# A one-core graph network kernel: x of the first two node blocks loaded apart, a shorter comparison table, eight places for gathered k rows, and GpSimd's constants ahead of the means

## The chip, the cores and the metric

The kernel runs on one core of one Trainium2 chip. The metric is device time in microseconds (us), the median of three runs. Before the change it is 1129.07 us (1128.46 to 1130.51). The profile is of one other execution of the same program, of 1127.15 us.

## What is computed

A layer of a graph network over 6250 nodes and 106250 edges, 256 wide, in float32. The edges come sorted by `dst`.

```
h  = relu(layernorm(x))                       # 6250 x 256
eq = h @ Wq + bq ;  ek = h @ Wk + bk          # per node
e  = edge_attr @ We + be                      # per edge, 106250 x 256
m  = relu(eq[dst] + ek[src] + e)
ft = segment_sum(m, dst)                      # back to nodes
out = x + ft @ Wr + br
```

## The kernel before, in words

The program is written by engine: each engine has its own list of instructions in an order fixed by hand, and semaphores join the lists. It has two stages.

**The node stage** handles x in 50 blocks of 128 nodes, two blocks to a pair, 25 pairs. `load_x` (L379, on SyncE's queue) loads x in six parts (`NORM_PARTS`, L49); the first part is four blocks in one transfer. For each block VectorE takes row statistics (`row_statistics`, L994), GpSimd makes the mean (`mean`, L595) and the variance (`variance`, L603) of a whole part, and ScalarE the square root (`deviation`, L740). ScalarE, GpSimd or VectorE subtract the mean and clip (`centre`, L752; `pool_centre`, L634; `vector_centre`, L1013); TensorE turns the result (`turn_h`, L1373), ScalarE and VectorE split it into a high and a low half (`h_hi`, L760; `h_lo`, L1024), TensorE multiplies by Wk (`k_product`, L1384), and ScalarE scales and copies the product (`copy_k`, L766), which SyncE stores as `k_table` in HBM. On ScalarE `deviation(0)` stands between the first four `centre` and the first `h_hi` (L811 to L816). On VectorE the low half of Wk, `w_lo` (L1102), stands right behind the statistics of the first four blocks (L1099 to L1103).

GpSimd's list begins with constants (L583 to L593), the longest of them `window_cols`, an iota of 131 times 48 columns (`PASSES` times `WIN`), then the means. Further constants (`later_constants`, L624) stand in its loop over pairs at i = 16 (L678), between two groups of the gathers `gather_x` (L650), which fetch the x rows of the first 512 edges; `pool_centre(20)` follows them.

**The edge stage** handles 208 groups of 512 edges, four groups to a body, 52 bodies. For each group GpSimd issues four indirect DMAs (`gather`, L701, L714), each of which fetches 128 rows of `k_table` into the ring `k_rows`, one place per group and four places. SyncE loads the edge features and a window of 48 rows of the q table. TensorE forms the edge product in PSUM (`edge_product`, L1441), VectorE adds the gathered rows (`add_rows`, L1172), ScalarE and VectorE split the message (`message_high`, L861; `message_low`, L1188), and TensorE sums it over nodes with a 0/1 matrix `send`, which VectorE makes by comparing the destination numbers with `window_cols` (`make_send`, L1162). The list of VectorE for a group is `add_rows`, `make_send`, `add_sum`, `edge_low`, `message_low` (`steps`, L1251).

Two waits tie GpSimd and VectorE together. A gather of group n waits until the rows of group n - 4 have been added (the ring), and `add_rows` of group n waits until GpSimd has written the descriptors of group n + 1 (`s_wrote`, L1178, `LEAD` = 2):

```python
after(pool, s_pre, n - 4)                                  # L709, in gather
dve.wait_ge(s_wrote, TILES * (n + LEAD))                   # L1178, in add_rows
```

Bodies 0 to 49 are written out; body 50 is a loop and body 51 stands behind it, both with registers for the group's number. There the offsets of a gather come from `idx`, a copy that ScalarE makes three groups ahead (`copy_idx`, L798), and `make_send` takes its columns at a place that a register gives.

## Time and profile before

| | |
|---|---|
| median of three runs | 1129.07 us |
| the profiled execution | 1127.15 us, its span 1125.3 us |
| busy: TensorE, weight loads, VectorE, ScalarE, GpSimd | 1085.7, 1063.5, 952.0, 855.8, 843.3 us |
| granted TensorE clock | 0.998 of full speed |
| gathers of k rows, `src_idx` ones | 796, 764.1 us busy, 960 ns each |
| DMA | 308.88 MB, mean 274 GB/s |

The busy times of all five are near each other, so their shares alone don't tell which engine sets the pace; that is read from the chain of work that ended last and from who waits for whom. The times of a timeline run from the start of the span. The node stage lies before about 64 us, the edge stage behind it.

### The profile page before, as it was taken

To read this page: it belongs to the slowest core of one execution; us is meant where nothing else is said; L and a number is where in the kernel's file an instruction comes from. 1 tells how busy PE (TensorE), PEld (TensorE's weight loads), DVE (VectorE), ACT (ScalarE), POOL (GpSimd) and SP (SyncE) were. 2 spreads that over 40 slices of the span, in tenths; PEclk is the share of its full clock that TensorE was granted. 3 is DMA by queue.
4 is the path that set the end of the run, shared out by engine and by line. 5 is a ranking of instruction groups with operands and counts; after the bars stand their busy time and mean duration, and the time that the engine had idled before them with its cause. 6 is when DMAs were issued, how large, how long until landed. Compare 5 with 4: busy or idle time off the path is not lost.

```text
span 1125.3 us, 28375 instructions
## 1 busy us (share of the span) xinstructions
PE 1085.7 (96%) x9170; PEld 1063.5 (95%) x9170; DVE 952.0 (85%) x1425; ACT 855.8 (76%) x1373; POOL 843.3 (75%) x947
## 2 busy tenths in 40 slices
PE   8989999999999999999999999999999999999997
PEld 8989999999999999999999999999999999998997
DVE  7878888888888888888888888888888888887886
ACT  7968877777777777777777778777787777876774
POOL 8877777777777777777777777777777777777773
PEclk9999999999999999999999999999999999999999
DMA  9889999999999999999999899999898998998882
GB/s 299 267 241 304 288 281 275 286 276 288 278 282 285 278 285 278 280 282 276 287 277 280 284 272 288 274 283 285 271 290 274 285 287 273 288 278 268 265 252 86
DMA packets 170744, 308.88 MB, mean 274 GB/s; under 512 B 30568, under 2 KB 116981, under 8 KB 170661
## 3 DMA queue, kind: packets, MB, share of 16 engines
q1 hardware_dynamic: 130212, 198.57, 53.4%
q0 software_dynamic: 39888, 108.97, 35.8%
q14 instruction: 69, 0.56, 0.1%
q10 hardware_dynamic: 560, 0.52, 0.1%
q8 instruction: 15, 0.25, 0.1%
HBM read 280.99 MB, written 26.95 MB: 274 GB/s over the span
## 4 chain that ended last, share of the span: by engine, by line
POOL 72%; issue 24%; PE 1%; DVE 1%; ACT 1%; DMA 1%; POOLq 0%; ACTq 0%; DVEq 0%; SPq 0%
POOL k_rows L714 69%; POOL hn L641 1%; PE p_sum L1360 0%; POOL window_cols L592 0%; DMA src_idx<-in_src_lanes 0%; POOL edge L654 0%; PE p_edge L1360 0%; ACT k_rows L784 0%; ACT hn L757 0%; PE p_sum L1476 0%; DVE stats L1002 0%; PE p_turn L1380 0%; DVE m_lo L1193 0%; DMA k_rows<-k_table,idx 0%; POOL norm L619 0%
## 5 line engine op out<-in xcount | busy, mean ns | idle before, releaser
L714 POOL DMA_INDIRECT k_rows<-k_table,src_idx x796 | 764.1, 960 | 242.8 <-issue 242.8
L1360 PE MATMUL p_edge<-we_hi,edge_hi 128*128 128x256 f32 x1662 | 471.7, 284 | 28.6 <-DVE m_lo L1193 27.3
L1360 PE MATMUL p_edge<-we_hi,edge_lo 128*128 128x256 f32 x1662 | 461.3, 278 | 0.0
L1360 PE MATMUL p_edge<-we_lo,edge_hi 128*128 128x256 f32 x1662 | 460.0, 277 | 0.0
L1184 DVE TENSOR_TENSOR p_edge<-p_edge,k_rows 128x1024 f32<-128x1024 f32 x208 | 256.1, 1231 | 153.5 <-DMA k_rows<-k_table,src_idx 112.8
L866 ACT ACTIVATE m_hi<-p_edge 128x1024 fp32r<-128x1024 f32 x208 | 213.8, 1028 | 204.6 <-DVE p_edge L1184 204.6
L1360 PEld LDWEIGHTS p_edge<-we_hi,edge_hi 128*128 128x128 f32 x1662 | 313.4, 189 | 46.6 <-ACT pick L858 21.4
L1360 PEld LDWEIGHTS p_edge<-we_lo,edge_hi 128*128 128x128 f32 x1662 | 314.3, 189 | 0.0
L1360 PEld LDWEIGHTS p_edge<-we_hi,edge_lo 128*128 128x128 f32 x1662 | 312.1, 188 | 0.0
L1159 DVE TENSOR_TENSOR edge_lo<-edge,edge_hi 128x1024 fp32r<-128x1024 f32 x208 | 253.5, 1219 | 0.0
L1193 DVE SCALAR_TENSOR_TENSOR m_lo<-p_edge,m_hi 128x1024 fp32r<-128x1024 f32 x208 | 253.3, 1218 | 0.0
L1455 PE MATMUL p_edge<-q_win,pick 98*128 98x256 f32 x831 | 233.2, 281 | 0.0
L809 ACT ACTIVATE edge_hi<-edge 128x1024 fp32r<-128x1024 f32 x208 | 217.8, 1048 | 2.3 <-PE p_edge L1455 2.2
L1476 PE MATMUL p_sum<-m_hi,send 128*48 128x256 f32 x831 | 200.7, 278 | 0.6 <-DVE m_lo L1193 0.6
L1476 PE MATMUL p_sum<-m_lo,send 128*48 128x256 f32 x831 | 200.4, 278 | 0.0
L1455 PEld LDWEIGHTS p_edge<-q_win,pick 98*128 98x128 f32 x831 | 156.0, 188 | 0.0
L855 ACT ACTIVATE rel_g<-rel_row,lane_node 96x512 int16<-96x512 int16 x208 | 147.2, 708 | 4.5 <-DMA rel_row<-rel_table 4.5
L858 ACT ACTIVATE pick<-rel_g 96x512 fp32r<-96x512 int16 x208 | 131.6, 633 | 6.6
L873 ACT ACTIVATE sum_rows<-p_sum 48x256 f32<-48x256 f32 x208 | 77.3, 372 | 33.3 <-PE p_sum L1476 29.7
L1476 PEld LDWEIGHTS p_sum<-m_hi,send 128*48 128x48 f32 x831 | 101.2, 122 | 0.9 <-DVE m_lo L1193 0.9
L1476 PEld LDWEIGHTS p_sum<-m_lo,send 128*48 128x48 f32 x831 | 101.0, 121 | 0.0
L1465 PE MATMUL p_turn<-ident,sum_rows 128*128 128x128 f32 x416 | 79.4, 272 | 0.9 <-ACT sum_rows L873 0.9
(159 smaller groups left out, 1111.2 us busy)
## 6 DMA issues: line engine op xcount, KB each, us to landing
edge<-in_edges SPq DMA_DIRECT2D x208, 512.0 KB, 5.2
rel_row<-rel_table SPq DMA_DIRECT2D x208, 96.0 KB
q_win<-q_table SPq DMA_DIRECT2D x416, 48.0 KB
k_rows<-k_table,src_idx POOLq DMA_INDIRECT x796
q_table<-hn SPq DMA_DIRECT2D x46, 256.0 KB
pre<-in_x SPq DMA_DIRECT2D x55, 128.0 KB, 3.7
out_rows<-pre SPq DMA_DIRECT2D x55, 128.0 KB, 1.7
k_table<-k_rows SPq DMA_DIRECT2D x23, 256.0 KB, 3.5
```

Source lines behind the costliest of these rows:

```text
L714: nc.gpsimd.indirect_dma_start(out=k_rows[:, slot, j, :], out_offset=None, in_=k_table, in_offset=bass.IndirectOffsetOnAxis(ap=offsets, ax ...
L809: nc.scalar.activation(edge_hi[:, slot % 2], edge[:, slot], ACT.Copy).then_inc(s_ehi, 1)
L855: nc.scalar.activation(gap[:], rel_row[:, slot, :], ACT.Abs, scale=-1.0, bias=lane_node[:, bass.ds(ps, 1)]).then_inc(s_gap, 1)
L858: nc.scalar.activation(pick[0:2 * WIN, slot % 2, :], gap[:], ACT.Relu, bias=1.0, scale=-1.0)\
L866: nc.scalar.activation(m_hi[:, slot % 2, cols], p_edge[:, slot % 2, cols], ACT.Relu).then_inc(s_mhi, 1)
L1159: nc.vector.tensor_tensor(edge_lo[:, slot % 2], edge[:, slot], edge_hi[:, slot % 2].bitcast(F32), ALU.subtract).then_inc(s_elo, 1)
L1184: nc.vector.tensor_tensor(p_edge[:, slot % 2, cols], p_edge[:, slot % 2, cols], k_rows[:, slot].rearrange("p t d -> p (t d)")[:, cols], AL ...
L1193: nc.vector.scalar_tensor_tensor(m_lo[:, slot % 2, cols], p_edge[:, slot % 2, cols], 0.0, m_hi[:, slot % 2, cols].bitcast(F32), ALU.max, A ...
L1360: ins = nc.tensor.matmul(target, a(h), b[:, h, :], start=(start and h == 0 and n == 0), stop=(stop and h == HALVES - 1 and n == 2))
L1455: ins = nc.tensor.matmul(target, pick[:, slot % 2, tile], q_win[:, slot, :], start=False, stop=True)
L1465: ins = nc.tensor.transpose(p_turn[:, 0, h * LANES:(h + 1) * LANES], sum_rows[:, slot % 2, h * LANES:(h + 1) * LANES], ident[:])
L1476: ins = nc.tensor.matmul(p_sum[0:WIN, 0, 0:D], send[:, slot % 2, j, :], m[:, slot % 2, j * D:(j + 1) * D], start=(j == 0 and m is m_hi), s ...
```

## The change

- **x**: the first part of x comes as two transfers of two blocks (`s_x0`, `s_x[0]`). GpSimd has a new step `mean_of_first_pair`, for which ScalarE's first pair of `centre` waits; `mean(0)` then covers blocks 2 and 3 only.
- **Constants**: `window_cols` has 48 columns, in place of 6288; a new table `pass_start` of 131 numbers goes with it. `later_constants` stands ahead of the means and no longer at i = 16.
- **The ring**: `k_rows` has eight places, two bodies' worth; gather n waits for group n - 8. The memory comes from `window_cols`, from `rel_idx` (now the bytes of `dst_idx`) and from `bias_raw` (now part of `pre`). Since a place now depends on a body's parity, GpSimd's and VectorE's loops run over pairs of bodies: 48 bodies are written out, bodies 48 and 49 are the loop, 50 and 51 stand behind it, so that 16 groups in place of 8 go by registers and `idx`.
- **The comparison**: where the pass is a register (those 16 groups), `make_send` subtracts `pass_start` and compares in one instruction with three operands.

```diff
 STATIC_BODIES = BODIES - 2
+KRING = 2 * UNROLL
+K_STATIC = STATIC_BODIES - 2
-FIRST_IDX = STATIC_BODIES * UNROLL
+FIRST_IDX = K_STATIC * UNROLL
...
-        window_cols = sb("window_cols", [LANES, PASSES * WIN], I16)
+        window_cols = sb("window_cols", [LANES, WIN], I16)
+        pass_start = sb("pass_start", [LANES, PASSES], F32)
...
-        rel_idx = sb("rel_idx", [LANES, GROUPS, TILES], F32)
+        rel_idx = dst_idx[:].bitcast(F32)
...
-        k_rows = sb("k_rows", [LANES, 4, TILES, D], F32)
+        k_rows = sb("k_rows", [LANES, KRING, TILES, D], F32)
...
-            for c in range(5):
+            sp.dma_start(x_all[:, FIRST_Q:FIRST_Q + 2, :], x_blocks[FIRST_Q:FIRST_Q + 2].rearrange("b p d -> p b d"))\
+                .then_inc(s_x0, 16)
+            sp.dma_start(x_all[:, FIRST_Q + 2:FIRST_Q + 4, :],
+                         x_blocks[FIRST_Q + 2:FIRST_Q + 4].rearrange("b p d -> p b d")).then_inc(s_x[0], 16)
+            for c in range(1, 5):
                 load_x(c)
...
+            def mean_of_first_pair():
+
+                m = minus_mean[:, 0:2]
+                pool.wait_ge(s_stats, 2)
+                link(nc.gpsimd.tensor_tensor(m, stats[:, 0:2, 1], stats[:, 0:2, 4], ALU.add))
+                nc.gpsimd.tensor_scalar(m, m, -0.5, None, ALU.mult).then_inc(s_mean0, 1)
...
+            later_constants()
+            mean_of_first_pair()
             for part in range(3):
                 mean(part)
...
-                if i == 16:
-                    later_constants()
...
-                after(pool, s_pre, n - 4)
+                after(pool, s_pre, n - KRING)
...
-                        out=k_rows[:, slot, j, :], out_offset=None, in_=k_table,
+                        out=k_rows[:, place, j, :], out_offset=None, in_=k_table,
...
-                act.wait_ge(s_mean, max(p for p, f in enumerate(FIRST_PAIR) if f <= i) + 1)
+                if i == 0:
+                    act.wait_ge(s_mean0, 1)
+                else:
+                    act.wait_ge(s_mean, max(p for p, f in enumerate(FIRST_PAIR) if f <= i) + 1)
...
+                if isinstance(ps, int):
+                    nc.vector.tensor_tensor(send[:, slot % 2], rel, cols, ALU.is_equal).then_inc(s_send, 1)
+                else:
+                    nc.vector.scalar_tensor_tensor(send[:, slot % 2], rel, pass_start[:, bass.ds(ps, 1)], cols,
+                                                   ALU.subtract, ALU.is_equal).then_inc(s_send, 1)
```

How the lists change. First GpSimd's list at the program's start, before (`ft` is the memory in which x lies, `norm` holds means and variances, `lane_node` is a table of node numbers):

```order
L584 IOTA lane_node 96x131
L586 IOTA lane_id 96x1
L589 AFFINE_SELECT ident<-ident 128x128
L591 MEMSET ft 128x512
L592 IOTA window_cols 128x6288
L600 TENSOR_TENSOR norm<-stats 128x4
L601 TENSOR_SCALAR norm<-norm 128x4
L607 TENSOR_TENSOR norm<-stats 128x4
```

and now:

```order
L611 MEMSET ft 128x512
L612 IOTA window_cols 128x48
L614 IOTA pass_start 128x131
L654 MEMSET bias_lanes 128x128
L655 MEMSET br_rows 128x256
L658 MEMSET bias_lanes 1x128 x2
L660 IOTA win_f 128x208
L621 TENSOR_TENSOR norm<-stats 128x2
L622 TENSOR_SCALAR norm<-norm 128x2
L629 TENSOR_TENSOR norm<-stats 128x2
L630 TENSOR_SCALAR norm<-norm 128x2
L636 TENSOR_TENSOR norm<-stats 128x4
```

The long iota is gone, five constants from the middle of the node stage and one new one stand in its place, and the mean is made in two steps of two blocks. Second, GpSimd's list in the node stage where the constants stood (`edge<-in_x,src_idx` are the gathers of `gather_x`, `hn<-ft,norm` is `pool_centre`), before:

```order
L622 TENSOR_TENSOR norm<-norm 128x12
L654 DMA edge<-in_x,src_idx 128x256 x2
L625 MEMSET bias_lanes 128x128
L626 MEMSET br_rows 128x256
L629 MEMSET bias_lanes 1x128 x2
L631 IOTA win_f 128x208
L654 DMA edge<-in_x,src_idx 128x256
L641 TENSOR_SCALAR hn<-ft,norm 128x256
```

and now:

```order
L651 TENSOR_TENSOR norm<-norm 128x12
L685 DMA edge<-in_x,src_idx 128x256 x3
L670 TENSOR_SCALAR hn<-ft,norm 128x256
L648 TENSOR_TENSOR norm<-norm 128x10
L649 TENSOR_TENSOR norm<-norm 128x10
```

The last gather and `pool_centre` follow the second gather at once. Third, SyncE's queue at the start, before:

```order
L383 DMA ft<-in_x 128x4x256 x2
L383 DMA ft<-in_x 128x8x256
L383 DMA ft<-in_x 128x12x256 x2
L392 DMA bias_raw<-in_bq 1x256
L392 DMA bias_raw<-in_bk 1x256
```

and now:

```order
L405 DMA ft<-in_x 128x2x256
L407 DMA ft<-in_x 128x2x256
L399 DMA ft<-in_x 128x4x256
L399 DMA ft<-in_x 128x8x256
L399 DMA ft<-in_x 128x12x256 x2
```

One transfer of four blocks became two of two, so that everything behind it on this queue is issued one DMA later.

## Rows read from the trace of the kernel before

**Rows 1.** The page, chain that ended last: shares of the span by engine.

```profile
POOL 72%; issue 24%; PE 1%; DVE 1%; ACT 1%; DMA 1%; POOLq 0%; ACTq 0%; DVEq 0%; SPq 0%
```

**Rows 2.** Waits of POOL, 64 to 1112 us: who for whom, total us, times, longest.

```profile
POOL k_rows L714 <- issue: 252.0, 826, 0.6
POOL k_rows L714 <- ACT idx L801: 0.3, 1, 0.3
```

**Rows 3.** Groups by line, POOL, 64 to 130 and 130 to 1064 us: busy, mean ns, idle before.

```profile
L714 POOL DMA_INDIRECT k_rows<-k_table,src_idx x48 | 51.2, 1067 | 14.9 <-issue 14.9
...
L714 POOL DMA_INDIRECT k_rows<-k_table,src_idx x744 | 708.9, 953 | 226.7 <-issue 226.7
```

**Rows 4.** Timeline of POOL, first and last gather: start, us, instruction, idle before.

```profile
64.48 1.06 POOL L714 DMA_INDIRECT k_rows<-k_table,src_idx  x1 [0.60 <-issue]
...
1108.79 0.95 POOL L714 DMA_INDIRECT k_rows<-k_table,idx  x1 [0.30 <-issue]
```

**Rows 5.** Timeline of POOL and DVE in the edge stage, two groups far apart.

```profile
609.30 1.21 DVE L1159 TENSOR_TENSOR edge_lo<-edge,edge_hi 128x1024 fp32r<-128x1024 f32 x1
610.08 1.26 POOL L714 DMA_INDIRECT k_rows<-k_table,src_idx  x1 [0.30 <-issue]
...
1042.13 1.22 DVE L1159 TENSOR_TENSOR edge_lo<-edge,edge_hi 128x1024 fp32r<-128x1024 f32 x1
...
1043.33 0.95 POOL L714 DMA_INDIRECT k_rows<-k_table,src_idx  x1 [0.30 <-issue]
```

**Rows 6.** Timeline of all engines, the first 10 us.

```profile
2.02 5.37 POOL L592 IOTA window_cols<- 128x6288 int16 x1
5.46 0.63 ACT L750 ACTIVATE w_hi<-k_rows 128x512 fp32r<-128x512 f32 x1 [2.71 <-DMA k_rows<-in_Wk]
5.74 1.40 DVE L1002 BATCH_NORM_STATS2 stats<-ft 128x6 f32<-128x256 f32 x4 [3.14 <-DMA ft<-in_x]
7.06 0.67 DVE L1102 TENSOR_TENSOR w_lo<-k_rows,w_hi 128x512 fp32r<-128x512 f32 x1
7.37 0.43 POOL L600 TENSOR_TENSOR norm<-stats 128x4 f32<-128x4 f32 x1
7.88 0.24 POOL L601 TENSOR_SCALAR norm<-norm 128x4 f32<-128x4 f32 x1
9.81 0.20 POOL L600 TENSOR_TENSOR norm<-stats 128x4 f32<-128x4 f32 x1
9.88 0.60 ACT L764 ACTIVATE hT_hi<-p_turn 128x512 fp32r<-128x512 f32 x1
```

**Rows 7.** Timeline of SyncE's queue: the second and third of the five loads of x.

```profile
1.24 1.05 SPq L383 DMA_DIRECT2D ft<-in_x  x2
```

**Rows 8.** Timeline of POOL, 43 to 49 us.

```profile
43.53 0.95 POOL L654 DMA_INDIRECT edge<-in_x,src_idx  x1 [0.30 <-issue]
44.47 0.23 POOL L625 MEMSET bias_lanes<- 128x128 f32 x1
...
46.27 0.98 POOL L654 DMA_INDIRECT edge<-in_x,src_idx  x1 [0.17 <-issue]
47.30 1.18 POOL L641 TENSOR_SCALAR hn<-ft,norm 128x256 f32<-128x256 f32 x1
```

**Rows 9.** Timeline of PE's weight loads, 48 to 52 us.

```profile
48.53 0.42 PEld L1380 LDWEIGHTS p_turn<-ident,hn 128*128 128x128 f32 x4 [0.36 <-POOL hn L641]
51.02 0.42 PEld L1380 LDWEIGHTS p_turn<-ident,hn 128*128 128x128 f32 x4 [0.25 <-POOL hn L641]
```

**Rows 10.** By the tile idx: gathers with register offsets, and ScalarE's copies: min/median/max ns.

```profile
L714 POOL DMA_INDIRECT k_rows<-k_table,idx x31: 942/946/1000, 1071.1 to 1108.8; - x31
L801 ACT COPY idx<-src_idx x8: 178/180/193, 1064.6 to 1099.6; 128x4 int32<-128x4 int32 x4, 128x4 int32 x4
```

**Rows 11.** Timeline of DVE: an operation with three operands, and make_send in the looped body.

```profile
55.41 0.38 DVE L1050 SCALAR_TENSOR_TENSOR spans<-ranges,win_f 128x208 f32<-128x208 f32 x1
...
1087.14 0.35 DVE L1167 TENSOR_TENSOR send<-rel_idx,window_cols 128x192 fp32r x1
```

More of the change, by code:

```diff
@@ L278, in gnn_program @@
         s_win = [sem(f"q_window_loaded_{u}") for u in range(UNROLL)]
-        s_rows = [sem(f"k_rows_gathered_{u}") for u in range(UNROLL)]
+        s_rows = [sem(f"k_rows_gathered_{u}") for u in range(KRING)]
         s_go = sem("gathers_may_start")
@@ L354, in pairs_of_passes, with place_of, body_of @@
             return eng.value_load(more_passes[0:1, 0:1], min_val=0, max_val=PASSES - 1) * (BODIES // 2) + BODIES // 2
+        def place_of(it, u):
+            if isinstance(it, int):
+                return it % 2 * UNROLL + u, it // 2
+            pair, half = it
+            return half * UNROLL + u, pair
+        def body_of(it):
+            return it if isinstance(it, int) else it[0] * 2 + it[1]
         SPAN_STEPS = 2 * CHUNKS + 11
@@ L591, in _ @@
             nc.gpsimd.memset(x_all[:, NODE_BLOCKS:BLOCKS, :], 0.0).then_inc(s_unused, 1)
-            nc.gpsimd.iota(window_cols[:], pattern=[[1, PASSES * WIN]], base=0, channel_multiplier=0,
+            nc.gpsimd.iota(window_cols[:], pattern=[[1, WIN]], base=0, channel_multiplier=0,
                            allow_small_or_imprecise_dtypes=True).then_inc(s_later, 1)
+            nc.gpsimd.iota(pass_start[:], pattern=[[WIN, PASSES]], base=0, channel_multiplier=0,
+                           allow_small_or_imprecise_dtypes=True).then_inc(s_later, 1)
+            def mean_of_first_pair():
[3 more added lines that the diff above has]
+                nc.gpsimd.tensor_scalar(m, m, -0.5, None, ALU.mult).then_inc(s_mean0, 1)
             def mean(part):
-                blocks = slice(*NORM_PARTS[part])
-                m = norm_of(minus_mean, part)
+                blocks = slice(NORM_PARTS[part][0] if part > 0 else 2, NORM_PARTS[part][1])
+                m = minus_mean[:, blocks]
                 pool.wait_ge(s_stats, NORM_PARTS[part][1])
@@ L726, in _ @@
                 gather(0, u)
-            bodies = passes_of(pool)
-            for it in range(1, STATIC_BODIES):
+            pairs = pairs_of_passes(pool)
+            for it in range(1, K_STATIC):
                 for u in range(UNROLL):
                     gather(it, u)
-            with pool.Fori(STATIC_BODIES, bodies - 1) as it:
-                for u in range(UNROLL):
-                    gather(it, u)
+            with pool.Fori(K_STATIC // 2, pairs - 1) as pair:
+                for half in range(2):
+                    for u in range(UNROLL):
+                        gather((pair, half), u)
             for u in range(UNROLL):
-                gather(bodies - 1, u, LAST_TILES if u == UNROLL - 1 else TILES)
+                gather((pairs - 1, 0), u)
+            for u in range(UNROLL):
+                gather((pairs - 1, 1), u, LAST_TILES if u == UNROLL - 1 else TILES)
         @block.scalar
@@ L996, in row_statistics @@
                 for c, (first, end) in enumerate(NORM_PARTS):
-                    if k == first:
+                    if k == first and c == 0:
+                        dve.wait_ge(s_x0, 16)
+                    elif k == first:
                         if c == NODE_PARTS:
@@ L1182, in add_rows @@
                 else:
-                    dve.wait_ge(s_rows[slot], 16 * TILES * (body if slot > 0 else body - 1) + 16 * tiles)
+                    dve.wait_ge(s_rows[place], 16 * TILES * (turn if place > 0 else turn - 1) + 16 * tiles)
                 nc.vector.tensor_tensor(p_edge[:, slot % 2, cols], p_edge[:, slot % 2, cols],
-                                        k_rows[:, slot].rearrange("p t d -> p (t d)")[:, cols], ALU.add)\
+                                        k_rows[:, place].rearrange("p t d -> p (t d)")[:, cols], ALU.add)\
                     .then_inc(s_pre, 1)
@@ L1249, in output_bias_low, with steps @@
                                         br_high[BR_LO:BR_LO + 1, :].bitcast(F32), ALU.subtract).then_inc(s_blo, 1)
-            def steps(it, first=False, q=False):
+            def steps(at_it, first=False, q=False):
+                it = body_of(at_it)
                 for u in range(UNROLL):
@@ L1260, in steps @@
                         after(dve, s_flo, it)
-                    add_rows(it, u)
+                    add_rows(at_it, u)
                     make_send(it, u)
@@ L1298, in _ @@
             dve.wait_ge(s_prep, PREP_STEPS + 1)
-            bodies = passes_of(dve)
+            pairs = pairs_of_passes(dve)
             steps(0, first=True, q=True)
-            for it in range(1, STATIC_BODIES):
+            for it in range(1, K_STATIC):
                 steps(it, q=it < Q_BODIES)
-            with dve.Fori(STATIC_BODIES, bodies - 1) as it:
-                steps(it)
+            dve.wait_ge(s_cleared, CLEAR_BODIES + 1)
+            with dve.Fori(K_STATIC // 2, pairs - 1) as pair:
+                steps((pair, 0))
+                steps((pair, 1))
+            steps((pairs - 1, 0))
+            bodies = pairs * 2
             def tail_low(t):
@@ L1328, in last_steps @@
                 w0 = window_of(it, 0)
-                add_rows(it, 3, True)
+                add_rows((pairs - 1, 1), 3, True)
                 after(dve, s_flo, it)
```

28 lines of the change are left out of this document (16 added, 12 removed).

## The prediction

> **What bounds the kernel now.** I read the chain of work that ended last, then who waits for whom, then the groups by line, then the timeline of single stretches. The chain says which engine sets the end: 72% of it is GpSimd's work and 24% issue [rows 1]. The waits say whether GpSimd itself is held up: through the edge stage every gather but one has only "issue" before it, at most 0.6 us, and the one left waited 0.3 us for an index copy; no gather waits for VectorE [rows 2]. So GpSimd paces the edge stage by its own work. From the start of the first gather to the start of the last lie 1108.79 - 64.48 = 1044.31 us [rows 4], for 826 steps (796 + 31 gathers less one), 1.264 us a step, of which about 0.30 us is the gap before a gather and 0.95 the gather [rows 3, 5]. The profiled execution is 64.5 us of node stage, 1044.3 us of gathers and 16.5 us of tail, 1125.3 us of span, and about 1.9 us around it: 1127.15 us. That is 1.92 us under the median of the runs, 1129.07, so I work out a difference and take it off both.
>
> A gather is not always 0.95 us: the first 48 average 1067 ns, the next 744 average 953 ns [rows 3]. The timeline shows why: at 610.08 a gather begins while VectorE's `edge_lo`, 609.30 to 610.51, is running, overlaps it for 0.43 us and takes 1.26, 0.31 us more [rows 5]. At 1043.33 a gather begins 0.02 us before an `edge_lo` ends (1042.13 + 1.22 = 1043.35) and takes 0.95 [rows 5]. So a gather that starts under this operation waits for its end, and some 0.43 - 0.31 = 0.12 us of overlap is free. Since `add_rows` waits for GpSimd's descriptors, the two engines run in step, and the end of `edge_lo` falls on the start of a gather in group after group; whatever makes VectorE later ahead of `edge_lo` there makes gathers longer.
>
> **The ring of eight: 0.** It takes away a wait that no gather has [rows 2]. It could matter only if GpSimd had time to run ahead, and GpSimd is the slowest. Neither a gain nor a loss can come of a wait that is never the last; the four more places hold rows that aren't there yet.
>
> **16 groups by register in place of 8: 0, at most +0.5 us.** Gathers with register offsets have a median of 946 ns [rows 10], no more than the others. The eight extra copies of indices cost ScalarE 180 ns each [rows 10], three groups ahead of their use: the last one ran at 1099.6 for a group whose last gather began at 1108.79, the first thus at about 1106.3. `make_send` in those groups becomes a three-operand instruction. None such is in the trace at this place; the nearest, over 208 columns, takes 0.38 us, and `make_send` over 192 takes 0.35 [rows 11]. So it may be 0.03 us longer, which lies inside the free 0.12 us; if all of it were passed on, 16 x 0.03 = 0.5 us. I take 0.
>
> **The start: -0.3 us, between -0.6 and 0.** The iota of 5.37 us ends at 7.39, the statistics of four blocks at 7.14 [rows 6], so it looks as if it held the mean up by a quarter of a microsecond. It didn't: the mean's first operation, 0.43 us long where the same at 9.81 takes 0.20, ends at 7.80, just after `w_lo` ends at 7.06 + 0.67 = 7.73 [rows 6]. Without the iota it would have started earlier and still waited for `w_lo`, like a gather for `edge_lo`. What remains is how much sooner `w_lo` ends. It stands behind the statistics of all four blocks. The 256 KB of Wk, issued at the same time as x, let ScalarE go on at 5.46, the 512 KB of x let VectorE go on at 5.74 [rows 6]; a half of x is a transfer of Wk's size, so I let its first statistics start at 5.46. Four then end at about 5.46 + 1.40 = 6.86 and `w_lo` at 7.46, 0.27 us sooner. The ends: if the second half comes one issue later (0.52 us, half of a row for two issues [rows 7]), at 6.26, its two end at 6.96 and the gain is 0.2; if the first half comes a whole microsecond sooner, the second half at 5.74 sets it: 5.74 + 0.70 = 6.44, a gain of 0.6; if something else is late, 0. Pair 0's own `centre` gains over a microsecond, but the path does not: ScalarE's `deviation(0)`, ahead of its first `h_hi` at 9.88 [rows 6], needs the variance of all four blocks, and that comes behind `mean(0)`, which `w_lo` still holds.
>
> Here the Trainium skill speaks against the change: its page "SBUF — State Buffer", section "Who interferes with whom", says that a VectorE instruction with two SBUF inputs contends with a GpSimd instruction that reads SBUF, and that whoever is later blocks fully. By that rule the step gives the 0.3 us above; without it, `mean(0)` would follow the statistics at once and the step would give about 1.0. The trace agrees with the rule (0.43 us for 0.2), except that gathers get 0.12 us of overlap free. The Trainium skill's page "DMA: Bandwidth & Descriptors", section "Anatomy of one DMA — SWDGE (gpsimd) path", has 2.0 us plus bytes over 436 GB/s for a transfer that GpSimd issues; if that held on SyncE's queue too, half of x would land 0.6 us sooner (an estimate from that page), and the step would give its full 0.6.
>
> The added work: two small operations of GpSimd, at most the 0.75 us from 7.37 to 8.12 that the mean of four blocks took [rows 6], in the time in which `mean(0)` waits for `w_lo` anyway; then `pass_start` (131 of the 6288 columns, about 0.1 us of the 5.37) and the moved constants, 46.27 - 0.17 - 44.47 = 1.63 us [rows 8], between 2.0 and about 3.9, before any x is there. Without that cover they would delay the first mean one for one. On SyncE every later load of x is issued 0.5 us later; one that now lands after VectorE is ready for it is the next to be late, at a price of at most those 0.5 us, within the range.
>
> **The constants' old place: -0.6 us, between -1.5 and 0.** Between the second and the last gather of x rows stood five constants: the last began at 46.27, and now follows the one before at 43.53 + 0.95 + 0.30 = 44.78, 1.49 us sooner [rows 8]. `pool_centre(20)` at 47.30 moves with it. TensorE waited for GpSimd's `hn` twice just behind, 0.36 and 0.25 us [rows 9]: 0.61 us that goes. I take this, since every pair passes through TensorE and it can gain no more than it waited; the rest of the 1.49 is slack that GpSimd gets. The lower end is 0, if ScalarE, which copies every product, binds in TensorE's stead; the upper 1.49, if everything behind followed GpSimd.
>
> **Sum.** 0 + 0 - 0.3 - 0.6 = -0.9 us: the profiled execution becomes about 1126.2, the median 1128.2. That is 0.08%, below the 0.2% (2.26 us) that a measurement of this kernel can tell from no change.
>
> **The rivals.**
> Faster: both terms at their full size, 0.6 + 1.5 = 2.1 us, and luck in the first 48 gathers, which lose 48 x (1.067 - 0.953) = 5.5 us to overlaps with VectorE; there the two engines are not yet in step, and a shift of tenths can spare or add several. With a fifth to a half of that spared, 3.2 to 4.9 us: 1124.2 to 1125.9. For it: GpSimd is on the chain. Against it: TensorE's waits add up to 0.61.
> No gain at all: the start stays bound by `w_lo` or by x, and ScalarE takes TensorE's place: 1129.1.
> Slower: the three-operand `make_send` is much longer in the looped bodies. Place: 16 groups, ahead of `edge_lo`. Price: beyond about 0.1 us each tenth costs 16 x 0.1 = 1.6 us, as gathers wait for the end of `edge_lo`. It decides from 0.1 + (2.26 + 0.9) / 16 = 0.3 us longer, 0.65 in all; at 0.4 it gives 1128.2 + 16 x 0.3 = 1133. Against it: 0.38 us for more columns [rows 11].
> The ring does not do what it says, as argued; that is part of the forecast and costs nothing.
>
> **How the numbers follow.** Forecast, a gain of 0.2 to 2.2 us: 0.58. No gain, or a little loss: 0.14, also within 0.2%. Faster by more than 2.26: 0.20. Slower by more, the long `make_send` or more overlaps in the first gathers: 0.08. So faster 0.20, same 0.72, slower 0.08. The three runs before spread from 0.6 under to 1.4 over their median. The range takes in the first part of the faster case and the spread above no gain: 1125.5 to 1130.3.
>
> **What would show it.** Right: the first statistics near 5.4, `w_lo` ending near 7.4, the first `h_hi` near 9.6; no long wait of TensorE for `hn` near 48; the first gather near 63.6 and the last 1044 us later; no change in the mean of the later gathers. Wrong: a first gather before 62.5 or after 64.5, a distance from first to last gather that is off by over 2 us, or `send` of over 0.45 us with longer gathers behind it in the last 16 groups.

## The result, and the profile after

Over 22 runs of each the median went from 1129.85 to 1127.62 us: ratio 0.9979, 95% interval 0.9972 to 0.9985, that is 1.7 to 3.2 us off, 2.4 by the ratio. A second comparison gave 0.9976 (0.9966 to 0.9986). So the change helps, by just about the 0.2% that one measurement can tell from no change; the forecast was 0.9 us, to 1128.2 within a range of 1125.5 to 1130.3. The measured gain is thus about two and a half times the forecast one. That 1127.62 lies as near to 1128.2 as it does is in part luck: the forecast started from 1129.07, the median of three runs, and over 22 runs the kernel before stands 0.8 us higher.

The two profiled executions, 1127.15 us before and 1127.28 after, hardly differ. That of before was a favourable one, 2.7 us below the median of the 22 runs, that of after 0.3 below its own. What one trace shows of a difference of 2 us in 1128 must therefore be taken stretch by stretch, and over several traces.

The chain of waits on the page of the changed kernel, and the first and the last gather in GpSimd's timeline (start, us, instruction, idle before), which answer to [rows 1, 4]:

```profile
POOL 67%; issue 23%; PE 4%; DMA 2%; DVE 2%; ACT 1%; POOLq 0%; SPq 0%; DVEq 0%; ACTq 0%
```

```profile
62.99 1.07 POOL L744 DMA_INDIRECT k_rows<-k_table,src_idx  x1 [0.60 <-issue]
...
1108.90 0.95 POOL L744 DMA_INDIRECT k_rows<-k_table,idx  x1 [0.30 <-issue]
```

The first gather starts 1.49 us sooner. From it to the last are 1045.91 us, 1.60 more than in the trace of before. GpSimd still paces the edge stage, as the groups of its gathers (64 to 130 us, then two kinds from 130 to 1064; busy, mean ns, idle before) and its waits (total us, times, longest) show:

```profile
L744 POOL DMA_INDIRECT k_rows<-k_table,src_idx x50 | 52.7, 1054 | 15.5 <-issue 15.5
...
L744 POOL DMA_INDIRECT k_rows<-k_table,src_idx x715 | 681.7, 953 | 218.0 <-issue 218.0
L744 POOL DMA_INDIRECT k_rows<-k_table,idx x27 | 27.2, 1006 | 8.2 <-issue 7.6 <-ACT idx L837 0.6
```

```profile
POOL k_rows L744 <- issue: 250.9, 822, 0.6
POOL k_rows L744 <- ACT idx L837: 1.5, 5, 0.3
```

Against [rows 2, 3] nothing has moved: 953 ns again, and a wait for an index copy is 0.3 us, as long as the gap it replaces. The 1006 ns of the new register gathers come from two long ones that meet `edge_lo` (1.73 us at 1031.88, 1.50 at 1052.95).

The start, which answers to [rows 6]:

```profile
4.45 0.75 DVE L1042 BATCH_NORM_STATS2 stats<-ft 128x6 f32<-128x256 f32 x2 [1.85 <-DMA ft<-in_x]
4.79 0.63 ACT L783 ACTIVATE w_hi<-k_rows 128x512 fp32r<-128x512 f32 x1 [2.03 <-DMA k_rows<-in_Wk]
...
5.53 0.75 DVE L1042 BATCH_NORM_STATS2 stats<-ft 128x6 f32<-128x256 f32 x2 [0.33 <-DMA ft<-in_x]
...
6.20 0.67 DVE L1142 TENSOR_TENSOR w_lo<-k_rows,w_hi 128x512 fp32r<-128x512 f32 x1
6.36 0.56 POOL L629 TENSOR_TENSOR norm<-stats 128x2 f32<-128x2 f32 x1 [0.54 <-DVE stats L1042]
...
9.00 0.58 ACT L800 ACTIVATE hT_hi<-p_turn 128x512 fp32r<-128x512 f32 x1
...
14.54 1.08 DVE L1042 BATCH_NORM_STATS2 stats<-ft 128x6 f32<-128x256 f32 x3 [0.36 <-DMA ft<-in_x]
```

Two blocks of x are there at 4.45 (all four were at 5.74), Wk at 4.79 (5.46). The mean of blocks 2 and 3 starts at 6.36 and ends at 6.92, just after `w_lo` at 6.87. The first `h_hi` comes 0.88 us sooner, and at 14.54 VectorE waits for a load of x (0.36 us) for which it did not wait before.

The old place of the constants. GpSimd's last two gathers of x and `pool_centre(20)`, which answer to [rows 8], then VectorE's statistics of these rows in the changed kernel:

```profile
42.84 0.97 POOL L685 DMA_INDIRECT edge<-in_x,src_idx  x1 [0.30 <-issue]
44.11 1.07 POOL L685 DMA_INDIRECT edge<-in_x,src_idx  x1 [0.30 <-issue]
45.21 1.18 POOL L670 TENSOR_SCALAR hn<-ft,norm 128x256 f32<-128x256 f32 x1
```

```profile
49.66 1.40 DVE L1042 BATCH_NORM_STATS2 stats<-edge 128x6 f32<-128x256 f32 x4
```

and the same statistics in the kernel before, a row that I had not read:

```profile
51.48 1.41 DVE L1002 BATCH_NORM_STATS2 stats<-edge 128x6 f32<-128x256 f32 x4 [0.93 <-DMA edge<-in_x,src_idx]
```

In the changed kernel TensorE's two weight loads there wait for nothing [rows 9], and VectorE does not wait for the gathered rows either.

`send`, by its tile (min, median, max ns), where [rows 11] gave the bound:

```profile
L1210 DVE TENSOR_TENSOR send<-dst_idx,window_cols x192: 341/348/418, 76.9 to 1036.2; 128x192 fp32r<-128x192 f32 x192
L1212 DVE SCALAR_TENSOR_TENSOR send<-dst_idx,pass_start,window_cols x16: 406/409/411, 1041.3 to 1115.8; 128x192 fp32r<-128x192 int16 x8, 128x192 fp32r<-128x192 f32 x8
```

Three operands cost 0.06 us more, inside the 0.12 us that are free.

### The profile page after: what moved, and what is told of

The parts are those of the page before. It is cut to its first block, busy times and chain, and to the rows that moved or that the text cites. A ratio compares the mean times of both kernels' runs of the same rounds, so it can differ in the third digit from the quotient of the medians.

```text
span 1125.7 us, 28447 instructions
## 1 busy us (share of the span) xinstructions
PE 1084.4 (96%) x9170; PEld 1061.7 (94%) x9170; DVE 952.6 (85%) x1425; ACT 856.6 (76%) x1381; POOL 840.1 (75%) x950
## 4 chain that ended last, share of the span: by engine, by line
POOL 67%; issue 23%; PE 4%; DMA 2%; DVE 2%; ACT 1%; POOLq 0%; SPq 0%; DVEq 0%; ACTq 0%
POOL k_rows L744 67%; PE p_sum L1409 2%; DMA k_rows<-k_table,idx 1%; PE p_edge L1409 1%; DMA k_table<-k_rows 1%; PE p_turn L1429 1%; PE p_sum L1525 0%; DVE m_lo L1237 0%; DMA ft<-in_x 0%; DVE stats L1042 0%; DVE p_edge L1228 0%; DVE edge_lo L1199 0%; ACT k_rows L820 0%; ACT hn L793 0%; ACT sum_rows L909 0%
## 5 line engine op out<-in xcount | busy, mean ns | idle before, releaser
L744 POOL DMA_INDIRECT k_rows<-k_table,src_idx x764 | 733.4, 960 | 233.3 <-issue 233.3
```

The source lines that it names most:

```text
L744: nc.gpsimd.indirect_dma_start(out=k_rows[:, place, j, :], out_offset=None, in_=k_table, in_offset=bass.IndirectOffsetOnAxis(ap=offsets, a ...
```

## Experiments

Twelve runs, in the order in which they ran. Each ratio is to the kernel before on the same chip; e6 and e7 are single runs and have none. The landmarks of their traces stand together here (us). "Tenth", "twelfth" and "last" are the starts of ScalarE's rows of that number that the timeline names `hT_hi`; "wait" is what VectorE's statistics of the gathered x waited for their data; "stretch" is from the first gather to the last; "sum" is the busy time of the 827 gathers that each trace has, by the groups.

| kernel | tenth | twelfth | wait | last | first gather | stretch | sum | profiled execution |
|---|---|---|---|---|---|---|---|---|
| before | 43.28 | 51.72 | 0.93 | 63.81 | 64.48 | 1044.31 | 793.6 | 1127.15 |
| before again (e8) | 42.84 | 51.41 | 2.30 | 64.57 | 65.25 | 1045.88 | 795.0 | 1129.48 |
| e5 short iota | 42.73 | 50.55 | 0 | 62.43 | 64.15 | 1043.06 | 792.3 | 1125.78 |
| after | 42.59 | 50.38 | 0 | 62.32 | 62.99 | 1045.91 | 795.0 | 1127.28 |
| after again (e11) | 42.93 | 50.68 | 0 | 62.61 | 63.28 | 1045.67 | 794.9 | 1127.38 |
| e1 x in one | 43.04 | 50.78 | 0 | 62.71 | 63.39 | 1047.40 | 796.5 | 1129.15 |
| e2 constants back | 42.67 | 51.11 | 0.87 | 63.14 | 63.82 | 1046.52 | 795.6 | 1128.82 |
| e3 wait as four | 42.46 | 50.25 | 0 | 62.18 | 63.11 | 1047.59 | 796.6 | 1129.15 |
| e4 ring of four | 42.59 | 50.34 | 0 | 62.27 | 62.95 | 1046.34 | 795.5 | 1127.78 |
| e10 constants behind x | 42.60 | 51.05 | 0 | 62.93 | 63.61 | 1045.16 | 794.4 | 1127.23 |
| e6 w_lo later | 42.50 | 50.28 | 0 | 62.21 | 62.89 | 1048.09 | 797.1 | 1129.37 |
| e7 send twice | 42.09 | 49.84 | 0 | 61.77 | 62.45 | 1064.85 | 813.9 | 1145.63 |
| e12 edge_lo in two | 42.48 | 50.23 | 0 | 62.17 | 62.85 | 1041.63 | 790.5 | 1122.87 |
| e13 before, in two | 43.14 | 51.61 | 0.95 | 63.68 | 64.36 | 1044.76 | 793.4 | 1127.53 |

### e1: x in one transfer again

The changed kernel without the split of x and without `mean_of_first_pair`:

```
-            sp.dma_start(x_all[:, FIRST_Q:FIRST_Q + 2, :], ...).then_inc(s_x0, 16)
-            sp.dma_start(x_all[:, FIRST_Q + 2:FIRST_Q + 4, :], ...).then_inc(s_x[0], 16)
-            for c in range(1, 5):
+            for c in range(5):
...
-            mean_of_first_pair()
```

> The changed kernel, but x of the first four blocks comes in one transfer and their mean is made in one step, as before the change. Theory (all of the gain comes from the node stage): the first statistics start near 5.7 us again and the first hT_hi near 9.7 in place of 9.00; what is lost at the first gather is between 0.4 and 0.9 us (62.99 becomes 63.4 to 63.9), and the time is 0.4 to 0.9 us above the changed kernel's, about 1.5 us below the kernel before. Rival (the split is swallowed later, since later parts of x or the source numbers arrive no sooner): first gather within 0.2 us of 62.99.

Measured: 1128.69 us (11 runs; before 1130.72), ratio 0.9978 (0.9969 to 0.9988); first gather at 63.39. Undoing the split loses nothing that the time shows. In the trace it is 0.4 us of first gather against the first trace of after, 0.1 against the second. Undoing it also delays Wk, whose own load is unchanged: ScalarE goes on with it at 5.55 here, and at 4.66 to 5.10 in the nine traces with x in two.

### e2: the constants back at i = 16

```
-            later_constants()
             mean_of_first_pair()
...
+                if i == 16:
+                    later_constants()
```

> The changed kernel, but GpSimd's five constants are made in the middle of the node stage again, between the gathers of x rows. Theory: the start stays as in the changed kernel (first hT_hi at 9.0), but TensorE waits for hn near 48 us again, 0.4 to 0.7 us in all, and the first gather comes 0.6 to 1.1 us later than 62.99. Rival (the constants there cost nothing, their stretch has slack): first gather within 0.2 us of 62.99.

Measured: 1129.04 us (9 runs), 0.9984 (0.9974 to 0.9994); first gather at 63.82, 0.83 later than in the first trace of after. TensorE waits for GpSimd's `hn` again, and VectorE for the gathered x:

```profile
47.95 0.42 PEld L1430 LDWEIGHTS p_turn<-ident,hn 128*128 128x128 f32 x4 [0.40 <-POOL hn L670]
50.41 0.42 PEld L1430 LDWEIGHTS p_turn<-ident,hn 128*128 128x128 f32 x4 [0.23 <-POOL hn L670]
```

```profile
50.84 1.41 DVE L1043 BATCH_NORM_STATS2 stats<-edge 128x6 f32<-128x256 f32 x4 [0.87 <-DMA edge<-in_x,src_idx]
```

Two waits come back together, so this run alone does not say which of them costs. The time is 0.6 us above that of the changed kernel by the ratios, which the intervals do not tell from nothing; the 0.83 us is read from the traces alone.

### e3 and e4: the ring

e3 keeps the eight places and lets a gather wait as if there were four:

```
-                after(pool, s_pre, n - KRING)
+                after(pool, s_pre, n - 4)
```

> The changed kernel with its eight places, but a gather of group n waits for group n - 4, as with four places. Theory (no gather ever waits for the ring): same time as the changed kernel within 0.5 us, first gather 63.0, the waits of GpSimd in the edge stage are issue alone. Rival (part of the measured 2.2 us comes from the wider ring): 0.7 us or more slower than the changed kernel, with the distance from first to last gather longer by that.

e4 is the kernel before with the split of x, the 48 columns and the early constants, but four places, eight register groups and no pairs of bodies:

```
-        window_cols = sb("window_cols", [LANES, PASSES * WIN], I16)
+        window_cols = sb("window_cols", [LANES, WIN], I16)
+        pass_start = sb("pass_start", [LANES, PASSES], F32)
...
+            later_constants()
+            mean_of_first_pair()
...
-                if i == 16:
-                    later_constants()
```

> The kernel before with the split of x, the short comparison table and the early constants, but with four places, loops over single bodies and 8 groups by register. Theory: the whole gain, so the same time as the changed kernel within 0.5 us, first gather at 63.0. Rival (the ring gives 0.7 us of the gain): 0.7 us above the changed kernel. A third reading (the 16 groups by register cost something): up to 1 us below the changed kernel, since only 8 groups use the three-operand comparison of 0.41 us.

Measured: e3 1128.4 us (9 runs), 0.9975 (0.9965 to 0.9984); e4 1127.9 us (7 runs), 0.9976 (0.9966 to 0.9987). Both intervals take in the 0.9979 of the whole change, so the ring and the pairs of bodies are worth nothing that can be seen, within the 1.1 us or so that the intervals leave either way, as [rows 2] said they would be.

### e5: the short iota alone

The kernel before with the small table, and with the three-operand comparison that goes with it in the eight register groups:

```
-            nc.gpsimd.iota(window_cols[:], pattern=[[1, PASSES * WIN]], ...
+            nc.gpsimd.iota(window_cols[:], pattern=[[1, WIN]], ...
+            nc.gpsimd.iota(pass_start[:], pattern=[[WIN, PASSES]], ...
```

> The kernel before with one part of the change alone: window_cols of 48 columns and pass_start in place of the 6288-column iota, and the three-operand comparison in the 16 groups of the register-driven bodies. Theory (the start is set by x, Wk and the mean of block 0, not by the iota): the iota's end moves from 7.39 us to near 3, yet mean(0) still ends with w_lo near 7.7, the first h_hi stays at 9.7 to 9.9 and the first gather at 64.2 to 64.6; the time is 0 to -0.3 us against the kernel before. Rival one (the iota held GpSimd and so the start): first h_hi 0.4 us sooner or more, first gather 63.9 or sooner, the time -0.5 us or better. Rival two, about what the first four runs left over (the kernels with the 48 columns came out 1.8 to 2.8 us below the kernel before, their first gathers only 0.7 to 1.5 us sooner): the 48 columns or the other places of the buffers shorten the edge stage itself; then the time falls by 0.7 to 1.2 us though the first gather does not move.

Measured: 1129.16 us (11 runs; before 1129.51), 0.9998 (0.9989 to 1.0007). GpSimd's timeline at the start, the rows of [rows 6] without the long iota:

```profile
2.02 0.17 POOL L593 IOTA window_cols<- 128x48 int16 x1
2.15 0.26 POOL L595 IOTA pass_start<- 128x131 f32 x1
7.13 0.57 POOL L603 TENSOR_TENSOR norm<-stats 128x4 f32<-128x4 f32 x1 [4.72 <-DVE stats L1005]
```

GpSimd is free 5 us sooner, the mean starts at 7.13 in place of 7.37 and still ends at 7.70; the first `h_hi` is at 9.78 (9.88 and 9.81 in the two traces of before). The 5.37 us iota cost nothing. For the second rival, 0.7 to 1.2 us from the 48 columns themselves, nothing speaks, as the ratio is 0.9998; but its interval reaches to 1.2 us off and does not exclude it.

The first gather, expected at 64.2 to 64.6, came at 64.15, but not for the expected reason. The node stage was as early as in the changed kernel (last `h_hi` at 62.43); the gather then waited for the last store of `k_table`, which no other first gather of the table did:

```profile
64.15 1.06 POOL L717 DMA_INDIRECT k_rows<-k_table,src_idx  x1 [1.64 <-DMA k_table<-k_rows]
```

### e8: the kernel before once more

No edit.

> The kernel before once more, unchanged, for a second trace of its edge stage and for what a difference of nothing measures. Theory (the first trace of it was a favourable one: its profiled execution is 1127.15 us where its median is 1129.85): the first gather comes again at 64.4 to 64.6 us, the stretch from the first gather to the last is 1045.5 to 1048 us instead of 1044.3, the page's span 1126.5 to 1129.5, the ratio to itself 0.999 to 1.001. Rival (the edge stage of before is really shorter, and the change gave 1.6 us of its gain back there): 1044.0 to 1044.8 again.

Measured: 1130.05 us against 1129.51 of the same kernel, 1.0009 (0.9998 to 1.0019). Its stretch is 1045.88, as long as that of the changed kernel, so nothing speaks for the change having given something back in the edge stage; the 1.60 us above are what the two traces of the kernel before differ by (1.57). The first gather missed the expectation: 65.25, 0.77 later with the same code. The place is this row:

```profile
52.24 1.40 DVE L1002 BATCH_NORM_STATS2 stats<-edge 128x6 f32<-128x256 f32 x4 [2.30 <-DMA edge<-in_x,src_idx]
```

Here the rows of the last gather of x, issued at 45.60, came 6.6 us later; in the first trace they took 5.2 (46.27 to 51.48).

### e6: w_lo behind the statistics of blocks 4 to 7

```
+            for k in range(NORM_PARTS[0][1], STATS_AHEAD):
+                row_statistics(k)
             dve.wait_ge(s_wsplit, 1)
             nc.vector.tensor_tensor(w_lo[:, :, 0:D], ...
-            for k in range(NORM_PARTS[0][1], STATS_AHEAD):
-                row_statistics(k)
```

> The changed kernel with VectorE's w_lo moved behind the statistics of blocks 4 to 7. Theory (w_lo, with two SBUF inputs, holds up a GpSimd operation that starts beside it until it ends): mean(0)'s first operation, which starts at 6.36 us and takes 0.56 in the changed kernel, takes 0.20; the second pair of hn starts near 6.9 instead of 7.27; w_lo runs at about 7.7 to 8.4, and now a GpSimd operation of the variance that starts in that time is the long one (0.4 to 0.7 us instead of 0.20), so that the first h_hi comes at 9.0 to 9.4 and nothing is won; time within 1 us of the changed kernel's runs. Rival (mean(0) waited for something else, its input or GpSimd itself): its first operation stays at 0.5 to 0.6 us, and no operation of the variance gets longer.

Measured: 1129.37 us (one run). VectorE and GpSimd in its timeline:

```profile
6.26 0.20 POOL L629 TENSOR_TENSOR norm<-stats 128x2 f32<-128x2 f32 x1 [0.52 <-DVE stats L1042]
...
7.66 1.40 DVE L1042 BATCH_NORM_STATS2 stats<-ft 128x6 f32<-128x256 f32 x4 [1.48 <-DMA ft<-in_x]
...
8.98 0.67 DVE L1144 TENSOR_TENSOR w_lo<-k_rows,w_hi 128x512 fp32r<-128x512 f32 x1
9.15 0.57 POOL L629 TENSOR_TENSOR norm<-stats 128x4 f32<-128x4 f32 x1 [0.76 <-DVE stats L1042]
```

The mean's operation takes 0.20 without `w_lo` beside it, and the next one that meets `w_lo` takes 0.57 and ends at 9.72, just behind it. That is the mechanism on which the start's term rested, now shown by moving it. The Trainium skill's page "SBUF — State Buffer", section "Who interferes with whom", gives the same rule: an operation of VectorE with two SBUF inputs and one of GpSimd that reads SBUF contend. The trace agrees (0.20 us becomes 0.57). Two details missed: `w_lo` came later than expected, since the statistics ahead of it waited 1.48 us for x, and the variance ahead of the first `h_hi` was done before it; so that came at 8.54, not at 9.0 to 9.4. Nothing is won all the same: VectorE starts the first `h_lo` only behind `w_lo`, at 9.66 (9.62 in the changed kernel), and TensorE's first product with Wk starts at 10.47 (10.45). The tenth `h_hi` is at 42.50.

### e7: one more comparison in 96 groups

```
+                    if n >= 96:
+                        after(dve, s_spare, n - 97)
+                        nc.vector.tensor_tensor(spare[:], rel, cols, ALU.is_equal).then_inc(s_spare, 1)
```

> The changed kernel with one more comparison of 0.35 us into a spare tile in each of the groups from 96 on (96 groups), which nothing reads; VectorE idles 0.8 to 1.1 us per group there. Theory (VectorE's operations with two SBUF inputs end just as the next gather starts, with about 0.12 us to spare, and a gather that starts beside one waits for its end): in each such group one gather, or two together, takes 0.17 to 0.31 us longer; the mean of a gather after 580 us rises by 0.04 to 0.08 us and the time by 16 to 29 us. Rival (what VectorE does beside its idle time costs nothing, and the three-operand comparison could have been in all 192 groups for free): the gathers keep their mean and the time stays within 1.5 us.

Measured: 1145.63 us (one run), some 18 over the changed kernel; the stretch and the sum of the gathers are 19 us longer, 0.2 us for each of the 96 added comparisons of 0.35 us, though VectorE idles before its next sum (0.64 us still). One group of its timeline:

```profile
807.79 1.23 DVE L1233 TENSOR_TENSOR p_edge<-p_edge,k_rows 128x1024 f32<-128x1024 f32 x1 [0.64 <-DMA k_rows<-k_table,src_idx]
...
809.20 0.35 DVE L1215 TENSOR_TENSOR send<-dst_idx,window_cols 128x192 fp32r<-128x192 f32 x1
809.32 1.05 POOL L746 DMA_INDIRECT k_rows<-k_table,src_idx  x1 [0.30 <-issue]
...
809.63 1.22 DVE L1201 TENSOR_TENSOR edge_lo<-edge,edge_hi 128x1024 fp32r<-128x1024 f32 x1
810.67 1.00 POOL L746 DMA_INDIRECT k_rows<-k_table,src_idx  x1 [0.30 <-issue]
```

The gather at 809.32 starts 0.23 us before `send` ends and takes 0.10 more than 0.95; that at 810.67 starts 0.18 before `edge_lo` ends and takes 0.05 more. Both fit a free overlap of 0.13, close to the 0.12 of the prediction. So time of VectorE just ahead of a gather costs, although no gather waits for a result of VectorE: as before, GpSimd's waits in this stage are issue and, eight times, an index copy.

### e10: the constants behind the last gather of x

e2 with the constants one place later, to part the two waits:

```
-                if i == 16:
-                    later_constants()
                 if i == 17:
                     gather_x(range(3, TILES))
+                    later_constants()
```

> The changed kernel with the later constants back among the node pairs, but behind the last gather of x instead of ahead of it. It tells which wait their old place caused. Theory (the constants delayed the last gather of x, and VectorE's statistics of those rows waited for it: 0.87 to 2.30 us in three of the four traces with the old place, nothing in any with the new one): the last gather of x starts at 43 to 44.5 us, the statistics near 49.7 start without a wait for a DMA, and most of the loss is gone: last h_hi at 62.2 to 62.7, first gather at 62.9 to 63.4, though TensorE still waits some 0.6 us for GpSimd's hn. Rival (the loss came through GpSimd's hn of pairs 20 and 21, which are as late as with the old place): first gather at 63.6 to 64.0 as in the kernel with the constants back, the time 1128.5 to 1129.5.

Measured: 1127.24 us (10 runs; before 1128.78), 0.9983 (0.9972 to 0.9995). The statistics have their data, TensorE still waits once:

```profile
49.68 1.40 DVE L1042 BATCH_NORM_STATS2 stats<-edge 128x6 f32<-128x256 f32 x4
```

```profile
50.35 0.42 PEld L1429 LDWEIGHTS p_turn<-ident,hn 128*128 128x128 f32 x4 [0.49 <-POOL hn L670]
```

First gather at 63.61 and last `h_hi` at 62.93: the theory had 62.9 to 63.4 and 62.2 to 62.7, so both are outside it, and the first gather is at the lower edge of the rival's 63.6 to 64.0. From the tenth to the twelfth `h_hi` it takes 8.45 us, like all traces with the old place but e5 (8.44 to 8.57), against 7.74 to 7.79 in all with the new one: that part goes with the late `hn`. From the twelfth to the last it takes 11.88, against 12.03 to 13.16 where VectorE waited: that part goes with the late rows. My theory, that most of the loss was theirs, fell for the usual trace; in this pair of stretches `hn` has 0.7 us, the rows 0.15 to 0.21 us where they were 0.9 late and 1.28 where they were 2.30 late (against 11.88).

### e11: the changed kernel once more

No edit.

> The changed kernel once more, unchanged, on this chip, for comparing the other two and for a second trace of it. Theory (its gain lies ahead of the first gather alone; the rest of a run varies by some us from one execution to the next): first gather at 62.4 to 63.1, the stretch from the first gather to the last 1045 to 1048.5, median 1127.3 to 1128.6, ratio to the kernel before 0.9975 to 0.9988. Rival (the edge stage is 0.5 us or more shorter too): ratio below 0.997 with the first gather where it was.

Measured: 1126.0 us (11 runs; before 1128.78), 0.9976 (0.9966 to 0.9986). The first gather is at 63.28, 0.2 later than expected; the stretch of 1045.67 is as expected.

### e12 and e13: edge_lo in two parts

e7 says that VectorE's place within a group matters. Part 0 of `edge_lo` (768 columns) stays, part 1 (256) goes behind `message_low`, and TensorE waits for part 1 in every group:

```
-                    edge_low(it, u + 2)
+                    edge_low(it, u + 2, 0)
                     message_low(it, u)
+                    edge_low(it, u + 2, 1)
...
-                if isinstance(n, int) and n < 2:
-                    after(pe, s_elo, n)
+                after(pe, s_elo, n)
```

> The changed kernel with edge_lo of a group made in two parts: 768 columns where it stands now, the last 256 behind message_low, where VectorE waits for gathered rows; TensorE waits for the second part in every group. Theory (a gather that starts beside an operation with two SBUF inputs waits for its end, and today's 1.22 us operation ends at the next gather's start with nothing to spare): the first part ends about 0.3 us ahead of the next gather, the second lies between two gathers; the sum of what the gathers take above 0.945 us each, 13.6 to 17 us in the traces so far, falls by 1.5 to 6 us, and the time with it, to 1122 to 1126.5. Rival (the second part, later in the group, is met by the following gather and holds it, or VectorE's extra 0.1 us and TensorE's wait delay the group): the sum stays or grows, the time is 1127 to 1133.

Measured on the changed kernel: 1123.52 us (5 runs; before 1128.51), 0.9956 (0.9940 to 0.9973), the fastest kernel here and 5 us under the one before. One group of its timeline:

```profile
500.94 0.95 POOL L744 DMA_INDIRECT k_rows<-k_table,src_idx  x1 [0.30 <-issue]
500.99 0.95 DVE L1202 TENSOR_TENSOR edge_lo<-edge,edge_hi 128x768 fp32r<-128x768 f32 x1
...
502.20 0.95 POOL L744 DMA_INDIRECT k_rows<-k_table,src_idx  x1 [0.30 <-issue]
503.00 0.42 DVE L1202 TENSOR_TENSOR edge_lo<-edge,edge_hi 128x256 fp32r<-128x256 f32 x1
...
503.45 0.94 POOL L744 DMA_INDIRECT k_rows<-k_table,src_idx  x1 [0.30 <-issue]
```

Part 0 ends at 501.94, 0.26 us ahead of the next gather, part 1 at 503.42, just ahead of the one after. The 827 gathers sum to 790.5 us against 795.0 and 794.9, and the stretch is 1041.63 against 1045.91 and 1045.67, as the theory had it. (The 13.6 to 17 us of excess in the expectation were added up from rounded rows; by the sums of the table 827 gathers of 0.945 us leave 10.8 to 15.6, and here 9.0.)

e13 is the same edit on the kernel before.

> The kernel before (ring of four, 6288-column iota, x in one load, constants in their old place) with edge_lo of a group in two parts as in the last run. Theory (the two gains are of different stretches and add: the change works ahead of the first gather, the two parts work on the gathers): first gather at 64.1 to 65.3 us as in the kernel before, the stretch from the first gather to the last 1041 to 1043, the sum above 0.945 us a gather 9.5 to 12 us, the time 2 to 4 us below the kernel before, ratio 0.9965 to 0.998. Rival (the two parts need the ring of eight or the earlier start, in which case the gathers would be no better here): the sum stays at 13 to 17 us and the ratio above 0.9985.

Measured: 1126.84 us (11 runs; before 1129.15), 0.9980 (0.9969 to 0.9992): 2.3 us, as expected, and with the 2.4 of the change nearly the 5.0 of both. But its trace does not show the gain where the theory puts it: stretch 1044.76 (expected 1041 to 1043), sum 793.4, no better than the first trace of before. Here the second part is often met, as the rival of e12 had it: ten gathers start within 0.1 us behind the start of a part 1 and take 1.16 or 1.17 us, six in the trace of e12. Its profiled execution, 1127.53, is 0.7 above its median, which does not cover the distance. That the gains add is shown by the times; that in this kernel the gathers carry it is not.

## Why the prediction was right, and where it was off

**The ring, the register groups, `make_send`: 0 foretold, 0 found** (e3, e4). Three operands cost 0.06 us where I had 0.03, inside the free overlap; the slower rival had needed 0.3. (One reading in this term was off, without effect: the first gather of the last group began at 1105.04, not at about 1106.3.)

**The iota: 0 foretold, 0 found** (e5), for the reason given: the mean waited for `w_lo`, not for GpSimd.

**The start: 0.3 foretold, about 0.46 kept.** The sizes at its head were off: half of x landed a whole microsecond sooner than I let it (4.45, not 5.46), Wk 0.67 us sooner, which I had not expected at all, and the first `h_hi` gained 0.88 in this pair of traces (9.78 to 9.98 with x in one, 8.97 to 9.52 with x in two, e6 apart). The upper end had been 0.6, and by its own rows should have been 0.7 (7.14 - 6.44); likewise the "about 1.0" without the wait for `w_lo` comes to about 0.7 (7.80 - 6.86 - 0.20). But a good part was lost again: at the tenth `h_hi` the nine traces with x in two are at 42.55 on average, the five with x in one at 43.01, though single traces overlap (42.09 to 42.93, and 42.73 to 43.28). One place of the loss is the one named in the prediction, a later load of x that now arrives after VectorE is ready for it (0.36 us at 14.54; 0.16 to 0.56 there in the other eight). By its time e1 does not show the split to be worth anything. That Wk lands sooner comes of the split (e1); how was not tried.

**The constants: 0.6 foretold, 0.8 to 2.0 found in a trace that pays in full, nearly nothing in one.** The step that failed is "it can gain no more than it waited", said of TensorE alone. TensorE's part was right: 0.7 us from the tenth to the twelfth `h_hi`. What I left out stands 0.46 us further on in the same trace, VectorE's 0.93 us wait at 51.48 for rows that the moved gather brings. I had looked at who waited for the engine that did the constants' work, not at who waited for the DMA queued behind it. The size is not fixed: `src_idx` was issued between 30.8 and 31.8 us, and the first gather of x, which waits for it, began between 35.5 and 36.9. In e5, where it began earliest of the five traces with the constants ahead of the last gather of x (35.89), neither wait appeared, and the last `h_hi` was as early as in the changed kernel; that the early `src_idx` is the reason rests on this one trace.

**Sum.** At the first gather, after and after again are at 63.1 on average, before and before again at 64.9, e13 (the same node stage) at 64.4 (e5 is left out, as its first gather waited for a store): 1.2 to 1.7 us gained where 0.9 was foretold, against 1.7 to 3.2 measured over the whole kernel. By its time no run tells the start's part alone or the constants' part alone from nothing; the division between them is read from the traces, and the times show only that the two together, without the ring (e4), give the whole gain. Whether what is left over, up to 2 us, is chance or lies behind the first gather stays open: in the six traces with the same code of the edge stage (after, after again, e1, e2, e6, e10) the stretch lies between 1045.16 and 1048.09.

**What would show it.** `w_lo` ended at 6.87 (7.4 foretold), the first `h_hi` at 9.00 (9.6), TensorE's waits near 48 were gone, the first gather came at 62.99 (63.6), inside the bounds of 62.5 to 64.5. The first statistics came at 4.45 (5.4), the later gathers kept their 953 ns, and the distance from first to last gather was 1045.91 (1044), 1.9 us off where 2 would have spoken against the prediction; e8 shows the same distance in the kernel before.

## What to carry to other kernels

When work is taken out of a queue, follow every item behind it, the DMAs first: their readers may wait further on, on another engine, than the waits on the queue's own results. A buffer ring buys nothing where the producer is the pace, and an idle consumer still costs if its operations hold up the producer; splitting one of those in two gave about as much here (2.3 us in e13) as the whole change. And a gain of 2 us is not read from one pair of traces of kernels whose executions spread over 4.7 us and more.

## What the runs showed of the hardware

A gather that starts while VectorE runs an operation with two SBUF inputs waits for its end, less some 0.12 us; one that starts first runs at full speed. Two groups, of the changed kernel and of e12 (above, 500.94), show both. In the changed kernel:

```profile
1031.57 1.22 DVE L1199 TENSOR_TENSOR edge_lo<-edge,edge_hi 128x1024 fp32r<-128x1024 f32 x1
1031.88 1.73 POOL L744 DMA_INDIRECT k_rows<-k_table,idx  x1 [0.30 <-issue]
```

The gather loses 0.78 us of the 0.91 that it overlaps; the one at 500.94, begun 0.05 us ahead of its `edge_lo`, loses nothing, and nor does `edge_lo`. In the trace of the kernel before, all 16 gathers that start under an `edge_lo` more than 0.2 us ahead of its end lose that overlap less 0.11 to 0.13 us.

It is not any operation of VectorE that does this. `add_rows`, as long as `edge_lo` but with one of its two inputs in PSUM, does not hold a gather that starts under it:

```profile
601.64 1.23 DVE L1228 TENSOR_TENSOR p_edge<-p_edge,k_rows 128x1024 f32<-128x1024 f32 x1 [0.82 <-DMA k_rows<-k_table,src_idx]
601.91 0.95 POOL L744 DMA_INDIRECT k_rows<-k_table,src_idx  x1 [0.30 <-issue]
```

Nearly 200 gathers start so in the trace of the kernel before, and none takes more than 0.96 us. The Trainium skill's page "SBUF — State Buffer", section "Who interferes with whom", infers that such an operation takes only the read side of the shared port and leaves a DMA issue of GpSimd alone; for these gathers, which read their indices from SBUF, the measurement decides otherwise.

The transfers of the node stage vary with the same code: the gathered rows of x came 5.2 and 6.6 us after the start of their gather (before, and before again), and `src_idx` 5.1 and 4.4 us after its issue (31.20 to 36.31 in after, 31.63 to 36.06 in after again). The granted clock, 0.998 in both traces of before, did not differ; what did is the wait for the rows, and from the twelfth `h_hi` to the last the second trace takes 1.07 us longer, against 0.77 at the first gather.
